# PSUM banks chosen per piece of work, and new instruction orders, in the two local-attention stages of an eight-stage kernel

## The chip, the cores and the metric

The kernel runs on the 8 cores of one Trainium2 chip. Each core computes one of 8 batch entries (512 tokens of 128 numbers) through the whole model with all weights; the cores don't talk to each other. The time is that of the slowest core, in microseconds of device time.

A core has TensorE (PE: matmuls and transposes, which write PSUM), VectorE (DVE), ScalarE (ACT), GpSimd (POOL) and SyncE, which issues the loads. PSUM has 8 banks of 128 x 512 fp32. Each engine runs its own instructions in the order in which they were written, and waits on semaphores for the others.

## What is computed

Eight blocks, each behind a layer norm, with another norm and a residual around it. The change concerns two of them, which the kernel calls l0ffn (6 layers, 16 heads, window 32) and l1ffn (2 layers, 8 heads, window 64). Both have the same layer; this is l1ffn's, cut:

```python
def _layer(x, wqkv, qs, ksc, wo, lg, lb, w1, b1, w2, b2):
    h = shift_token(x)                      # second half of the channels: the token before
    q, k, v = jnp.split(h @ wqkv, 3, axis=-1)   # heads of 64 channels
    q = l2norm(q) * qs
    k = l2norm(k) * ksc
    q, k = rotary_xpos(q, k)
    o = local_attention(q, k, v)            # windows of WINDOW tokens, each with the one before it
    x = x + o.reshape(b, n, INNER) @ wo
    h = shift_token(x)
    h = (h - mu) / jnp.sqrt(var + 1e-05) * lg + lb
    a, g = jnp.split(h @ w1 + b1, 2, axis=-1)
    h = a * jax.nn.gelu(g, approximate=False)
    x = x + h @ w2 + b2
    return x
```

## The kernel before

`local_layers` writes both stages. A layer's 512 tokens are done in 2 chunks (`NC`) of 256, so l0ffn has 12 chunks and l1ffn 4 (`CHUNKS`). A chunk has two tiles of 128 tokens (`CT`). Its work is cut into pieces, each a small function that issues a few instructions on one engine, waits ahead of them for the results that it names, and counts a semaphore up behind them:

- TensorE: `turn_input` (transposes the chunk), `project(i, u)` (u = 0 to 3: q of tile 0, k of tile 0, q and k of tile 1; in l0ffn each fills two banks), `project_values(i, m)` (V, one bank each; 8 per chunk in l0ffn, 4 in l1ffn), `turn_unit(i, u)` (transposes normed and rotated q or k), `scores(i, n)` (n = tile and group of 8 heads; 4 per chunk in l0ffn, 2 in l1ffn; two banks), `turn_probs(i, n)`, `weigh_values(i, n)` (O), `mix_heads(i, t)` (O times wo), `shift_tokens`, `turn_normed`, `gate_and_up(i, c)` (c = 0 to 2) and `down`.
- ScalarE: `keep_input`, `square`, `root` (norms of q and k), `keep_turned`, `exponent(i, n)` (8 instructions, one per head), `keep_probs`, `keep_out`, `deviation`, `keep_normed`, `gelu`, `upper_part` (the rounded half of the next layer's weights) and `fetch(i, k, function)`, one tiny activation that has the function's table loaded early.
- VectorE: `rest_of_input`, `rotate`, `norms`, `over_length`, `maximum(i, n)`, `sums(i, n)`, `keep_values(i, m)` (V out of PSUM), `add_attention`, `moments`, `normalise`, `hidden(i, c)` and, last in a chunk, `add_mlp` (line 1171).
- GpSimd: `rotated`, `unit`, `weigh(i, n)` (the probabilities times one over their sum), `split` and `tables` (the next layer's weights and tables).

The order on each engine is written out by hand as a loop over chunks, once for l0ffn (`HG == 2`) and once for l1ffn; pieces of neighbouring chunks stand interleaved. A bank is protected by the order and by waits: some pieces get a further point to wait for (`past(...)`), the end of the bank's reader. Banks have fixed roles: 0 to 3 hold q and k and, in the same pairs, the scores; 4 and 5 hold both `turn_unit` and `turn_probs`; 6 holds the turned input, O, the turned normed rows, one gate and `down`; 7 holds V, `mix_heads` and two gates.

In the compiled program `project` and `project_values` are both line 1297, and a matmul of two fp32 operands shows as two records in the trace.

Of the kernel before, what the change touches and what calls it, by code (L numbers as in the profile page):

```python
# [15 lines left out]
P = 128  # L16
# [60 lines left out]
BQ = 64  # L77
# [592 lines left out]
def local_layers(nc, C, plan, start, name, H, DEPTH, WIN):  # L670
# [48 lines left out]
    shifted = ps[:, 7, TC:2 * TC].rearrange("p (t e) -> p t e", t=CT)  # L719
# [5 lines left out]
    MLP_BANK = (7, 6, 7)  # L725
# [23 lines left out]
    def score(n):  # L749

        pair = 2 * (n % 2)
        return ps[:, pair:pair + 2, 0:4 * NK].rearrange("p b (h n) -> p b h n", n=NK)
# [12 lines left out]
    def pool(eng):  # L765
# [51 lines left out]
        if HG == 2:  # L817
            for i in range(-2, CHUNKS + 0):
                if there(i + 1):
                    unit(i + 1, 1)  # L820
                    rotated(i + 1, 0)
                    unit(i + 1, 0)
                    rotated(i + 1, 3)
                if turns(i):
                    split((i + 1) // NC, 2)
                if there(i + 1):
                    rotated(i + 1, 2)
                    weigh(i + 1, 1)
                    unit(i + 1, 3)
                    unit(i + 1, 2)  # L830
                if turns(i + 1):
                    split((i + 2) // NC, 1)
                if there(i + 1):
                    weigh(i + 1, 0)
                if turns(i + 1):
                    split((i + 2) // NC, 0)
                    tables((i + 2) // NC)
                if there(i + 1):
                    weigh(i + 1, 3)
                    weigh(i + 1, 2)  # L840
                if there(i + 2):
                    rotated(i + 2, 1)
        else:
            for i in range(0, CHUNKS + 1):
                if there(i):
                    rotated(i, 0)
                    unit(i, 0)
                    rotated(i, 1)
                    unit(i, 1)
                    rotated(i, 2)  # L850
                    unit(i, 2)
                    rotated(i, 3)
                    unit(i, 3)
                if turns(i):
                    split((i + 1) // NC, 0)
                    tables((i + 1) // NC)
                    split((i + 1) // NC, 1)
                if turns(i - 1):
                    split(i // NC, 2)
                if there(i):  # L860
                    weigh(i, 0)
                    weigh(i, 1)

    def act(eng):
        def keep_input(i, *after):
            hold(eng, after)
            at = WIN + i % NC * TC
            for k, a in enumerate((0, 64)):
                eng.wait_ge(*PE.at(i, "yT"))
                nc.scalar.activation(hT[a:a + 64, 0, at + k:at + k + TC], ps[a:a + 64, 6, 0:TC],  # L870
                                     ACT.Copy).then_inc(*A(i, "hT", k))

        def square(i, u, *after):
            hold(eng, after)
            eng.wait_ge(*PE.at(i, "qk", u))
            for hf in range(halves):
                nc.scalar.activation(sq[:, u % 2, hf * 512:(hf + 1) * 512],  # L877
                                     C.bank(2 * (u % 2) + hf), ACT.Square).then_inc(*A(i, "sq", u, hf))
# [6 lines left out]
        def keep_turned(i, u, *after):  # L885
# [4 lines left out]
            src = ps[:, 4:4 + halves, :].rearrange("p b (c n) -> p (b c) n", n=P)  # L890
# [10 lines left out]
        def keep_probs(i, n, *after):  # L901
            hold(eng, after)
            eng.wait_ge(*PE.at(i, "pT", n))
            nc.scalar.activation(pT[0:NK, n % 2], ps[0:NK, 4:6, :].rearrange("p b (h n) -> p (b h) n", n=P),  # L904
                                 ACT.Copy).then_inc(*A(i, "pT", n))

        def keep_out(i, n, *after):
# [4 lines left out]
                                 ps[:, 6, :].rearrange("p (c n) -> p c n", c=4), ACT.Copy).then_inc(*A(i, "aoT", n))  # L912
# [6 lines left out]
        def keep_normed(i, *after):  # L919
# [4 lines left out]
            nc.scalar.activation(hnT[:, :], ps[:, 6, 0:TC], ACT.Identity, bias=cols[:, 1:2],  # L924
                                 scale=cols[:, 0:1]).then_inc(*A(i, "hnT"))

        def gelu(i, c, *after):
# [3 lines left out]
            nc.scalar.activation(ge[0:m, c, :], ps[0:m, MLP_BANK[c], 0:TC], ACT.Gelu,  # L931
# [17 lines left out]
        if HG == 2:  # L949
            for i in range(-1, CHUNKS + 0):  # L950
                if there(i):
                    root(i, 2)
                    fetch(i, 0, ACT.Exp)
                    keep_probs(i, 1)
                if turns(i):
                    upper_part((i + 1) // NC, 0)
                if there(i):
                    keep_turned(i, 3)
                    keep_out(i, 1)
                    keep_turned(i, 2)  # L960
                if there(i + 1):
                    keep_input(i + 1)
                if there(i):
                    exponent(i, 3)
                    keep_probs(i, 0)
                    exponent(i, 2)
                    fetch(i, 1, ACT.Sqrt)
                if there(i + 1):
                    square(i + 1, 1)
                if there(i):  # L970
                    keep_out(i, 0)
                    keep_probs(i, 3)
                if there(i + 1):
                    square(i + 1, 0)
                if there(i):
                    keep_out(i, 3)
                    keep_probs(i, 2)
                if there(i + 1):
                    root(i + 1, 1)
                if there(i):  # L980
                    keep_out(i, 2)
                if there(i + 1):
                    square(i + 1, 3)
                    root(i + 1, 0)
                if turns(i + 1):
                    upper_part((i + 2) // NC, 1)
                if turns(i):
                    upper_part((i + 1) // NC, 2)
                if there(i + 1):
                    keep_turned(i + 1, 1)  # L990
                    root(i + 1, 3)
                if there(i):
                    deviation(i)
                    fetch(i, 2, ACT.Gelu)
                if there(i + 1):
                    square(i + 1, 2)
                if there(i):
                    keep_normed(i)
                    gelu(i, 2)
                if there(i + 1):  # L1000
                    keep_turned(i + 1, 0)
                if there(i):
                    gelu(i, 1)
                    gelu(i, 0)
                    fetch(i, 3, ACT.Exp)
                if there(i + 1):
                    exponent(i + 1, 1)
                    exponent(i + 1, 0)
                    fetch(i + 1, 4, ACT.Sqrt)
        else:  # L1010
            for i in range(-2, CHUNKS + 0):
                if there(i + 1):
                    square(i + 1, 1)
                    root(i + 1, 0)
                if there(i):
                    keep_out(i, 0)
                    keep_probs(i, 1)
                if there(i + 1):
                    root(i + 1, 1)
                    square(i + 1, 2)  # L1020
                if there(i):
                    keep_out(i, 1)
                if there(i + 1):
                    root(i + 1, 2)
                if turns(i + 1):
                    upper_part((i + 2) // NC, 0)
                if there(i + 1):
                    square(i + 1, 3)
                    keep_turned(i + 1, 0)
                if there(i):  # L1030
                    deviation(i)
                if there(i + 1):
                    keep_turned(i + 1, 1)
                if turns(i + 1):
                    upper_part((i + 2) // NC, 1)
                if there(i + 1):
                    root(i + 1, 3)
                    fetch(i + 1, 0, ACT.Gelu)
                if turns(i):
                    upper_part((i + 1) // NC, 2)  # L1040
                if there(i + 1):
                    keep_turned(i + 1, 2)
                if there(i):
                    keep_normed(i)
                    gelu(i, 0)
                    gelu(i, 1)
                if there(i + 1):
                    keep_turned(i + 1, 3)
                if there(i):
                    gelu(i, 2)  # L1050
                    fetch(i, 1, ACT.Exp)
                if there(i + 1):
# [6 lines left out]
                if there(i + 2):  # L1059
                    square(i + 2, 0)  # L1060
                if there(i + 1):
# [1635 lines left out]
```

## Time and profile before

| | us |
|---|---|
| median of three runs | 1217.04 (1216.05 to 1217.14) |
| the profiled execution | 1228.94 |
| its span, slowest core | 1227.1 |
| spans of the 8 cores | 1208.8 to 1227.1 |
| l0ffn, first to last `add_mlp` start | 217.4 to 692.2 |
| l1ffn, first to last `add_mlp` start | 845.1 to 925.6 |
| TensorE, VectorE, ScalarE, GpSimd busy | 979.7, 819.1, 664.6, 557.2 |

The profile is of one execution on core 6, the slowest. Its page has shares over the whole span, in which eight stages with different limits are mixed; so a stage is read by its own window. Rows of the timeline are merged runs of one line's instructions: start, length, engine, line, operation, what is written and read, count, and in brackets the idle time of the engine ahead of it with what ended it.

### The profile page before, as it was taken

The numbers are of one execution on the slowest core, as the hardware profiler recorded it, in microseconds if no ns is written. First come the engines' busy times: TensorE is split into PE (matmuls) and PEld (weight loads), VectorE is DVE, ScalarE is ACT, GpSimd is POOL, SyncE is SP. The second block draws the span as 40 slices with busy tenths as digits, with TensorE's granted clock in tenths as the row PEclk, the third lists the DMA queues.
The fourth block names the chain that finished last, engine by engine and source line by source line (L and its number), as shares of the span: only waits on it lengthen the run. The fifth ranks groups of instructions, "written<-read, shape, count | busy, mean of one in ns | idle before, by whom it ended". The sixth has DMA issues, their size and how long they took to land. (4 is left out here: it accounts for less than half of the span.)

```text
span 1227.1 us, 21673 instructions; the slowest of 8 cores (1208.8 to 1227.1 us)
## 1 busy us (share of the span) xinstructions
PE 979.7 (80%) x8504; PEld 740.2 (60%) x8521; DVE 819.1 (67%) x1707; ACT 664.6 (54%) x1479; POOL 557.2 (45%) x414
## 2 busy tenths in 40 slices
PE   6897579988988988998898599678878867967742
PEld 4674457766766766776675456556656655645532
DVE  3664568778677776877866454367744686588867
ACT  2543357777777777778767366357753511121231
POOL 2442255856756657657644045246511423466000
PEclk8998779999999999999999999869988867877975
DMA  7000110020020020020000300100004000000000
GB/s 223 2 1 1 39 54 2 2 89 2 2 90 1 2 90 2 17 74 1 1 2 2 132 17 1 67 1 1 1 1 151 1 0 19 1 1 1 1 0 9
DMA packets 4613, 33.91 MB, mean 28 GB/s; under 512 B 416, under 2 KB 1440, under 8 KB 2080
## 3 DMA queue, kind: packets, MB, share of 16 engines
q1 hardware_dynamic: 4512, 32.51, 8.2%
q8 instruction: 69, 1.13, 0.4%
q14 instruction: 32, 0.26, 0.1%
HBM read 32.25 MB, written 0.26 MB: 26 GB/s over the span
## 5 line engine op out<-in xcount | busy, mean ns | idle before, releaser
L800 POOL TENSOR_TENSOR l0ffn_rq<-l0ffn_rq,l0ffn_r 128x1024 f32<-128x1024 f32 x48 | 113.4, 2364 | 94.0 <-DVE l0ffn_r L1106 94.0
L1297 PE MATMUL ps<-l0ffn_wqkv_upper,l0ffn_hT 128*96 128x512 f32 (+1 forms) x384 | 134.2, 431 | 21.0 <-DVE l0ffn_va L1133 8.7
L813 POOL TENSOR_TENSOR l0ffn_pr<-l0ffn_pr,l0ffn_rec 128x768 f32<-128x768 f32 x48 | 71.4, 1488 | 106.6 <-DVE l0ffn_rec L1127 106.6
L898 ACT ACTIVATE l0ffn_pr<-ps,l0ffn_negmax 128x96 f32<-128x96 f32 x384 | 92.6, 369 | 26.1 <-DVE l0ffn_negmax L1119 26.0
L1133 DVE COPY l0ffn_va<-ps 96x512 f32<-96x512 f32 x96 | 64.0, 667 | 54.3 <-PE ps L1297 54.0
L807 POOL TENSOR_TENSOR l0ffn_rq<-l0ffn_rq,l0ffn_rn 128x1024 f32<-128x1024 f32 x48 | 90.9, 1903 | 9.4 <-DVE l0ffn_rn L1114 8.5
L943 ACT ACT_TABLE_LOAD x72 | 92.4, 1283 | 1.3
L1297 PEld LDWEIGHTS ps<-l0ffn_wqkv_upper,l0ffn_hT 128*96 128x96 f32 (+1 forms) x384 | 59.1, 180 | 38.4 <-DVE l0ffn_va L1133 11.6
L1297 PE MATMUL ps<-l0ffn_wqkv_lower,l0ffn_hT 128*128 128x512 f32 (+1 forms) x192 | 77.0, 401 | 0.0
L1324 PE MATMUL ps<-ident,l0ffn_rq 128*128 128x128 f32 x384 | 51.3, 277 | 19.2 <-ACT l0ffn_pT L904 13.7
L284 PE MATMUL ps<-ones,ident 128*128 128x128 f32 x288 | 46.3, 337 | 23.9 <-DVE bn_st L231 23.9
L1102 DVE TENSOR_TENSOR l0ffn_rq<-ps,l0ffn_tables_scaled 128x1024 f32<-128x1024 f32 x48 | 57.7, 1202 | 11.3 <-ACT l0ffn_squares L877 11.3
L1369 PE MATMUL ps<-l0ffn_pT,l0ffn_va 96*64 96x64 f32 x1536 | 55.3, 225 | 8.0 <-ACT l0ffn_pT L904 8.0
L1106 DVE TENSOR_TENSOR l0ffn_r<-ps,l0ffn_tables_scaled 128x512 f32<-128x512 f32 x96 | 61.3, 679 | 0.0
L1369 PEld LDWEIGHTS ps<-l0ffn_pT,l0ffn_va 96*64 96x64 f32 x1536 | 48.7, 138 | 20.8 <-ACT l0ffn_pT L904 13.4
L877 ACT ACTIVATE l0ffn_squares<-ps 128x512 f32<-128x512 f32 x96 | 51.7, 592 | 17.2 <-PE ps L1297 17.1
L1324 PEld LDWEIGHTS ps<-ident,l0ffn_rq 128*128 128x128 f32 x384 | 43.7, 142 | 27.7 <-ACT l0ffn_pT L904 19.3
L284 PEld LDWEIGHTS ps<-ones,ident 128*128 128x128 f32 x288 | 44.9, 250 | 25.0 <-issue 25.0
L1088 DVE TENSOR_REDUCE l0ffn_n_or_least<-l0ffn_squares 128x16 f32<-128x1024 f32 x48 | 58.0, 1208 | 0.0
L454 POOL TENSOR_TENSOR l0attn_pr<-l0attn_pr,l0attn_rec 128x512 f32<-128x512 f32 x32 | 33.3, 1041 | 53.8 <-DVE l0attn_rec L537 53.7
L1119 DVE TENSOR_REDUCE l0ffn_negmax<-ps 128x8 f32<-128x768 f32 x48 | 45.7, 952 | 15.7 <-PE ps L1346 15.0
L227 ACT ACTIVATE bn_ve<-bn_mv,eps 128x4 f32<-128x4 f32 x16 | 4.8, 297 | 93.8 <-DVE bn_mv L235 93.8
(460 smaller groups left out, 2636.8 us busy)
## 6 DMA issues: line engine op xcount, KB each, us to landing
weights<-in_l0ffn_qkv SPq DMA_DIRECT2D x6, 1600.0 KB, 8.1
weights<-in_l0ffn_rest SPq DMA_DIRECT2D x6, 1049.0 KB, 6.6
weights<-in_l2ffn SPq DMA_DIRECT2D x1, 2288.0 KB, 10.7
weights<-in_l3attn SPq DMA_DIRECT2D x1, 2209.0 KB, 18.0
weights<-in_l2attn SPq DMA_DIRECT2D x1, 1990.0 KB, 8.5
weights<-in_l0attn SPq DMA_DIRECT2D x1, 1712.0 KB, 10.3
weights<-in_l1ffn_qkv SPq DMA_DIRECT2D x2, 832.0 KB, 9.8
weights<-in_l1ffn_rest SPq DMA_DIRECT2D x2, 793.0 KB, 11.5
```

The lines of the kernel that those rows point to most:

```text
L284: nc.tensor.matmul(C.ps[:, 0, 0:P], C.ident[:, :], C.ones[:, :], start=True, stop=True)
L800: nc.gpsimd.tensor_tensor(rq[:, u], rq[:, u], r2[:, u % 2], ALU.add).then_inc(*G(i, "rot", u))
L807: nc.gpsimd.tensor_tensor(v, v, rn[:, u % 2, :].unsqueeze(2).to_broadcast([P, H, E]), ALU.mult).then_inc(*G(i, "unit", u))
L813: nc.gpsimd.tensor_tensor(pr[:, n % 4], pr[:, n % 4], rec[:, n % 4, :].unsqueeze(2).to_broadcast([P, 8, NK]), ALU.mult).then_inc(*G(i, "pr ...
L898: nc.scalar.activation(pr[:, n % 4, h, :], score(n)[:, h // 4, h % 4, :], ACT.Exp, bias=nm[:, n % 4, h:h + 1]).then_inc(*A(i, "exp", n, h))
L943: nc.scalar.activation(early[:, k:k + 1], C.ones[:, 0:1], function).then_inc(*A(i, "early", k))
L1088: nc.vector.tensor_reduce(n2_or_least[:, x, :, 0], sq[:, x, :].rearrange("p (h e) -> p h e", h=H), AX, ALU.add).then_inc(*V(i, "n2sum", u))
L1106: last = nc.vector.tensor_tensor(dst[:, :, a:a + E // 2], banks[:, :, b:b + E // 2], sn[:, a:a + E // 2].unsqueeze(1).to_broadcast([P, H, ...
L1133: nc.vector.tensor_copy(va[0:NK, j, hf * 512:(hf + 1) * 512], C.bank(7, NK)).then_inc(*V(i, "va", m))
L1297: product = nc.tensor.matmul(out, hT[:, part, at:at + n], w[:, col:col + 512], start=(k == 0), stop=(k == 2))
L1324: product = nc.tensor.transpose(ps[:, 4 + c // 4, c % 4 * P:(c % 4 + 1) * P], rq[:, u, c * P:(c + 1) * P], C.ident[:, :])
L1369: product = nc.tensor.matmul(ps[r:r + 64, 6, o:o + BQ], va[0:NK, 2 * t + b, v:v + E], pT[0:NK, n % 2, h % 2 * 4 + h // 2, b * BQ:(b + 1) * ...
```

## The change

Banks are no longer tied to roles. A table, one for l0ffn and one for l1ffn, gives each piece the bank that it uses: the four projections, turned units, the pieces of V, scores, turned probabilities, O and gates each have entries of their own. The pieces read their bank from it. The orders on all four compute engines are written anew for both stages, with the waits that the new sharing of banks needs. The pieces themselves, their shapes and their number are the same. In l0ffn `fetch` stands four times per chunk where it stood five times; in l1ffn three times in both. Nothing outside `local_layers` is touched.

```diff
-    MLP_BANK = (7, 6, 7)
+    if HG == 2:
+        bank = dict(yT=3, qk=(0, 6, 0, 2), qkT=(2, 4, 0, 2), V=(7, 6, 6, 5, 1, 7, 4, 2), S=(2, 0, 6, 4),
+                    pT=(0, 2, 4, 4), O=(0, 7, 6, 5), mix=7, hnT=5, gate_up=(7, 4, 5), down=4)
+    else:
+        bank = dict(yT=3, qk=(2, 7, 6, 5), qkT=(3, 0, 7, 2), V=(6, 3, 2, 1), S=(4, 0),
+                    pT=(0, 2), O=(4, 2), mix=4, hnT=4, gate_up=(6, 0, 3), down=7)
...
         def keep_out(i, n, *after):
...
-                                 ps[:, 6, :].rearrange("p (c n) -> p c n", c=4), ACT.Copy).then_inc(*A(i, "aoT", n))
+                                 ps[:, bank["O"][n], :].rearrange("p (c n) -> p c n", c=4), ACT.Copy).then_inc(*A(i, "aoT", n))
...
     def pe(eng):
...
             for i in range(-2, CHUNKS + 0):
...
-                if there(i + 1):
-                    project(i + 1, 0, past(A, i, "exp", 2, 7))
...
+                if there(i + 1):
+                    turn_probs(i + 1, 1, past(V, i + 1, "va", 7))
+                if there(i + 2):
+                    project(i + 2, 0, past(A, i + 1, "aoT", 0), past(V, i + 1, "va", 4))
+                if there(i + 1):
+                    turn_probs(i + 1, 2, past(A, i + 1, "exp", 3, 7))
+                if there(i + 2):
+                    project(i + 2, 3, past(A, i + 1, "pT", 1))
```

Two places of the new orders. The first is TensorE in l0ffn, around `project(1, 0)` (rows with 128x512, two matmuls with the upper and one with the lower half of the weights for each of its two banks). Rows with 96x128 are `turn_probs`, rows with 64x64 `weigh_values`, 128x128 from `l0ffn_aoT` is `mix_heads`. Before, `turn_probs(0, 3)` stands ahead of the projection, and `weigh_values(0, 3)`, `turn_probs(0, 2)` and `mix_heads(0, 0)` behind it:

```order
L1356 MATMUL ps<-ident,l0ffn_pr 96x128 x8
L1297 MATMUL ps<-l0ffn_wqkv_upper,l0ffn_hT 128x512 x2
L1297 MATMUL ps<-l0ffn_wqkv_lower,l0ffn_hT 128x512
L1297 MATMUL ps<-l0ffn_wqkv_upper,l0ffn_hT 128x512 x2
L1297 MATMUL ps<-l0ffn_wqkv_lower,l0ffn_hT 128x512
L1369 MATMUL ps<-l0ffn_pT,l0ffn_va 64x64 x16
L1356 MATMUL ps<-ident,l0ffn_pr 96x128 x8
L1381 MATMUL ps<-weights,l0ffn_aoT 128x128 x8
```

After, `turn_probs(0, 1)`, then `project(1, 0)`, `turn_probs(0, 2)` and `project(1, 3)`:

```order
L1352 MATMUL ps<-ident,l0ffn_pr 96x128 x8
L1292 MATMUL ps<-l0ffn_wqkv_upper,l0ffn_hT 128x512 x2
L1292 MATMUL ps<-l0ffn_wqkv_lower,l0ffn_hT 128x512
L1292 MATMUL ps<-l0ffn_wqkv_upper,l0ffn_hT 128x512 x2
L1292 MATMUL ps<-l0ffn_wqkv_lower,l0ffn_hT 128x512
L1352 MATMUL ps<-ident,l0ffn_pr 96x128 x8
L1292 MATMUL ps<-l0ffn_wqkv_upper,l0ffn_hT 128x512 x2
```

The three projections of the next chunk move close together, ahead of most of this chunk's weighting, and `project(1, 0)` now stands behind the wait for `keep_out(0, 0)`.

The second place is ScalarE in l0ffn, around the exponents of a chunk's second half (`l0ffn_pr`, x8 per `exponent`). `ACT_TABLE_LOAD` with `l0ffn_early` is a `fetch`, `l0ffn_pT` is `keep_probs`, `l0ffn_aoT` is `keep_out`. Before:

```order
L943 ACT_TABLE_LOAD
L943 ACTIVATE l0ffn_early<-ones 128x1
L904 ACTIVATE l0ffn_pT<-ps 96x1024
L892 ACTIVATE l0ffn_kT<-ps 128x8x128
L911 ACTIVATE l0ffn_aoT<-ps 128x4x128
L892 ACTIVATE l0ffn_qT<-ps 128x8x128
L870 ACTIVATE l0ffn_hT<-ps 64x256 x2
L898 ACTIVATE l0ffn_pr<-ps,l0ffn_negmax 128x96 x8
L904 ACTIVATE l0ffn_pT<-ps 96x1024
L898 ACTIVATE l0ffn_pr<-ps,l0ffn_negmax 128x96 x8
L943 ACT_TABLE_LOAD
```

After:

```order
L947 ACT_TABLE_LOAD
L947 ACTIVATE l0ffn_early<-ones 128x1
L896 ACTIVATE l0ffn_qT<-ps 128x8x128
L896 ACTIVATE l0ffn_kT<-ps 128x8x128
L908 ACTIVATE l0ffn_pT<-ps 96x1024
L874 ACTIVATE l0ffn_hT<-ps 64x256 x2
L902 ACTIVATE l0ffn_pr<-ps,l0ffn_negmax 128x96 x16
L947 ACT_TABLE_LOAD
L947 ACTIVATE l0ffn_early<-ones 128x1
L881 ACTIVATE l0ffn_squares<-ps 128x512 x2
L915 ACTIVATE l0ffn_aoT<-ps 128x4x128
```

The two exponents are now next to each other, no copy of O stands ahead of them any more, and behind them come the load of the square root's table, the next chunk's first squares and the copy of this chunk's first O.

## Rows read from the trace of the kernel before

**Rows 1.** The page's head: the span.

```profile
span 1227.1 us, 21673 instructions; the slowest of 8 cores (1208.8 to 1227.1 us)
```

**Rows 2.** Ten chunks of l0ffn: busy us (instructions) by engine, PEclk, DMA share, GB/s.

```profile
217.42:656.26 438.84, 387.99 (x4423) 301.06 (x4421) 326.69 (x582) 337.05 (x745) 278.14 (x166) 1.00 0.08 26
```

**Rows 3.** Lines of `add_mlp` and `add_attention`: count, duration, first and last start.

```profile
L1171 DVE TENSOR_TENSOR y<-l0ffn_yb,ps x12: 355/357/422, 217.4 to 692.2; 128x256 f32<-128x256 f32 x12
L1171 DVE TENSOR_TENSOR y<-l1ffn_yb,ps x4: 420/422/422, 845.1 to 925.6; 128x256 f32<-128x256 f32 x4
...
L1139 DVE TENSOR_TENSOR l0ffn_yb<-y,ps x12: 420/422/422, 200.4 to 681.5; 128x256 f32<-128x256 f32 x12
```

**Rows 4.** Timeline of VectorE: the eleventh `add_mlp` of l0ffn.

```profile
656.26 0.36 DVE L1171 TENSOR_TENSOR y<-l0ffn_yb,ps 128x256 f32<-128x256 f32 x1
```

**Rows 5.** TensorE's waits in those ten chunks: total us, times, longest us.

```profile
PE ps L1324 <- ACT l0ffn_pT L904: 12.4, 10, 1.3
PE ps L1401 <- DVE nb L1157: 9.0, 10, 0.9
PE ps L1297 <- DVE l0ffn_va L1133: 7.2, 10, 0.7
```

**Rows 6.** Timeline of TensorE in a steady chunk: turned probabilities, a projection, a weighting.

```profile
408.62 1.03 PE L1356 MATMUL ps<-ident,l0ffn_pr 128*96 128x128 f32 x8
409.41 0.71 PE L1297 MATMUL ps<-l0ffn_wqkv_upper,l0ffn_hT 128*128 128x512 f32 x2
...
411.56 1.15 PE L1369 MATMUL ps<-l0ffn_pT,l0ffn_va 96*64 96x64 f32 x32 [0.53 <-ACT l0ffn_pT L904]
```

**Rows 7.** Timeline of VectorE in the same chunk: one `maximum`.

```profile
404.15 0.94 DVE L1119 TENSOR_REDUCE l0ffn_negmax<-ps 128x8 f32<-128x768 f32 x1
```

**Rows 8.** Timeline of ScalarE in the same chunk: exponent, table load, squares, copy of O.

```profile
405.71 1.92 ACT L898 ACTIVATE l0ffn_pr<-ps,l0ffn_negmax 128x96 f32<-128x96 f32 x8
407.65 1.28 ACT L943 ACT_TABLE_LOAD   x1
...
409.06 1.07 ACT L877 ACTIVATE l0ffn_squares<-ps 128x512 f32<-128x512 f32 x2
410.01 0.60 ACT L911 ACTIVATE l0ffn_aoT<-ps 128x512 f32<-128x512 f32 x1
```

**Rows 9.** Timeline of TensorE in l0ffn's front, at half clock: two projections' starts.

```profile
142.09 1.20 PE L1297 MATMUL ps<-l0ffn_wqkv_upper,l0ffn_hT 128*128 128x512 f32 x2 [2.58 <-DVE l0ffn_hT L1080]
...
144.79 1.05 PE L1297 MATMUL ps<-l0ffn_wqkv_upper,l0ffn_hT 128*128 128x512 f32 x2
```

**Rows 10.** Long waits of TensorE, and stretches around them (cores 0 and 6 second).

```profile
153.51 1.09 PE L1324 MATMUL ps<-ident,l0ffn_rq 128*128 128x128 f32 x8 [3.24 <-POOL l0ffn_rq L807]
...
148.20:158.30 10.10, 4.19 (x21) 2.98 (x21) 9.33 (x17) 4.10 (x9) 8.57 (x4) 1.00 0.00 0
...
685.04 0.44 PE L1401 MATMUL ps<-ident,nb 128*128 128x128 f32 x2 [2.10 <-DVE nb L1157]
...
683.00:696.00 13.00, 8.90 (x40) 6.83 (x41) 4.42 (x18) 7.03 (x12) 0.00 (x0) 0.74 0.00 1
...
683.00:696.00 13.00, 8.01 (x52) 6.49 (x53) 6.37 (x27) 7.03 (x12) 0.00 (x0) 1.00 0.18 59
...
901.53 0.74 PE L1297 MATMUL ps<-l1ffn_wqkv_upper,l1ffn_hT 128*128 128x512 f32 x2 [1.78 <-DVE l1ffn_va L1133]
...
902.50:905.90 3.40, 2.95 (x11) 2.43 (x11) 2.02 (x3) 1.45 (x3) 1.63 (x2) 0.50 0.00 0
```

**Rows 11.** Timeline of ScalarE and TensorE in l1ffn: input, exponent, wait before a projection.

```profile
873.33 0.78 ACT L870 ACTIVATE l1ffn_hT<-ps 64x256 fp32r<-64x256 f32 x2 [0.60 <-PE ps L1291]
874.14 2.18 ACT L898 ACTIVATE l1ffn_pr<-ps,l1ffn_negmax 128x128 f32<-128x128 f32 x8
...
874.83 0.74 PE L1297 MATMUL ps<-l1ffn_wqkv_upper,l1ffn_hT 128*128 128x512 f32 x2 [1.53 <-DVE l1ffn_va L1133]
```

**Rows 12.** The page: table loads that `fetch` asks for.

```profile
L943 ACT ACT_TABLE_LOAD x72 | 92.4, 1283 | 1.3
```

More of the change, by code:

```diff
@@ L817, in pool @@
         if HG == 2:
-            for i in range(-2, CHUNKS + 0):
-                if there(i + 1):
[L820 to L823, printed above, removed]
+            for i in range(-1, CHUNKS + 0):
+                if there(i):
+                    weigh(i, 3)
                 if turns(i):
@@ L951, in act @@
                 if there(i):
[L952 to L960, printed above, removed]
+                    keep_probs(i, 0)
                 if there(i + 1):
@@ L1002, in act @@
-                if there(i):
                     gelu(i, 1)
[L1004 to L1040, printed above, removed]
@@ L1178, in dve @@
         if HG == 2:
[L1179 to L1202 removed]
+            for i in range(-2, CHUNKS - 1):
                 if there(i + 2):
@@ new lines, in pe @@
+                if there(i + 2):
+                    project(i + 2, 3, past(A, i + 1, "pT", 1))
+                if there(i + 1):
+                    weigh_values(i + 1, 1, past(V, i + 2, "sin", 1))
+                    turn_probs(i + 1, 3, past(A, i + 1, "pT", 2))
+                    weigh_values(i + 1, 2)
+                if there(i + 2):
+                    project(i + 2, 2, past(V, i + 2, "sin", 0))
+                if there(i + 1):
+                    weigh_values(i + 1, 3)
+                    mix_heads(i + 1, 0)
+        else:
+            for i in range(0, CHUNKS + 2):
+                if there(i - 2):
+                    down(i - 2)
@@ L1492, in pe @@
                 if there(i - 1):
[L1493 removed]
+                    turn_probs(i - 1, 1, past(V, i, "sin", 0))
+                    weigh_values(i - 1, 0)
+                    weigh_values(i - 1, 1)
+                    mix_heads(i - 1, 0)
                 if there(i):
[L1495 to L1498 removed]
@@ L1499, in pe @@
-                if there(i):
-                    project(i, 2, past(V, i, "sin", 0))
-                if there(i - 1):
-                    turn_probs(i - 1, 1)
-                    mix_heads(i - 1, 0, past(V, i - 1, "va", 3))
-                    weigh_values(i - 1, 1)
-                if there(i):
-                    project(i, 3, past(V, i, "sin", 1))
+                    turn_unit(i, 0)
                 if there(i - 1):
```

390 lines of the change are left out of this document (204 added, 186 removed).

## The prediction

> **What bounds the kernel now.** First the length of one step, then who is busiest in it, then what it waits for. The two local-attention stages work in chunks of 256 tokens, and `add_mlp` ends a chunk, so its starts are the milestones [rows 3, 4]: stage l0ffn ends its 12 chunks from 217.4 to 692.2 us, and from the first to the eleventh (656.26) a chunk takes 438.84 / 10 = 43.88 us. l1ffn has 4 chunks, (925.6 - 845.1) / 3 = 26.8 us each. In the steady stretch of l0ffn the granted clock is 1.00 and TensorE is busy 387.99 of 438.84 us [rows 2]: 38.8 us per chunk of work and 5.1 us of waiting. No other engine has more: ScalarE 33.7, VectorE 32.7, GpSimd 27.8. So TensorE sets the pace but for its waits, each about 1.3 us or less, in ten places or so. The largest, 12.4 us in ten chunks, is `turn_unit` (L1324) standing until `keep_probs` (L904) has emptied banks 4 and 5, which both kinds of turning use; the projections of V wait for VectorE's copy out of bank 7 (7.2 us), the only bank they have [rows 5]. These are waits for a bank, and they are what the change can take. The rest of the program (1227.1 us of span [rows 1] without these stages) is untouched.
>
> **The change, part by part.** No piece of work is added or dropped except table loads of ScalarE: 60 by hand in place of 72, one less in each of the 12 chunks of l0ffn. A load is 1.28 us [rows 12], or 1.5 with its small activation, but ScalarE is idle for 10 us of every chunk (43.9 less 33.7), so I count this at nothing by itself. It counts where a load lies on the path (below). The floor is a chunk without any wait, 38.8 us. To see what remains above it I follow the new orders by hand through one chunk, with durations from the rows of before.
>
> The new orders leave one large wait. TensorE has `project(c+1,0)` in banks 0 and 1, and bank 0 holds the product O of `weigh_values(c,0)`. So it waits for `keep_out(c,0)`, which on ScalarE stands behind `exponent(c,3)`, a table load and `square(c+1,1)`. The ring that this closes:
>
> From the start of `project(c+1,0)` TensorE runs everything except `weigh_values(.,0)`, one projection and one `turn_probs` until the end of `scores(.,3)`: 38.8 less (1.09 + 1.56 + 0.9) = 35.3 us [rows 2, 6]. Then `maximum(.,3)` on VectorE, 0.94 [rows 7] and 0.1 for two hand-overs; `exponent(.,3)`, 1.95; the table load until the square can start, 409.06 - 407.63 = 1.43; the squares until the copy can start, 0.95; the copy, 0.60; a hand-over, 0.05 [rows 8]. That is 6.0, together 41.3, and I take 41.4. TensorE has 3.5 us of work in those 6.1 and waits 2.6 us, once per chunk.
>
> Does anything else in the 35.3 us run wait? The walk, in us from the start of `project(c+1,0)`, each piece of TensorE with its end: projection 1.6, `turn_probs(2)` 2.5, projection 4.0, `weigh_values(1)` 5.1, `turn_probs(3)` 6.0, `weigh_values(2)` 7.1, projection 8.6, `weigh_values(3)` 9.7, `mix_heads` 11.6, `turn_unit(1)` 12.5, `mix_heads` 14.4, `turn_unit(0)` 15.3, V 16.2, `shift_tokens` 16.8, `scores(1)` 18.1, V 18.9, `scores(0)` 20.2, V 21.0, `turn_normed` 21.2, two of V 22.9, `turn_unit(2)` 23.8, three `gate_and_up` 26.8, `turn_unit(3)` 27.7, V 28.5, `down` 30.0, `turn_probs(0)` 30.9, V 31.7, `turn_input` 31.8, `scores(2)` 33.1, V 33.9, `scores(3)` 35.2. On the other engines the pieces that these ask for are ready at 16.6 (`keep_turned(0)`, asked for at 16.8 by `scores(1)`), 20.4 (`normalise`, at 21.0), 26.9 (`hidden(0)`, at 27.7), 28.0 (`hidden(1)`, at 28.5), 29.9 and 30.9 (`keep_turned(2)` and `(3)`, behind the last Gelu and the load of Exp; at 30.0 and 30.9). So the second half of the turned units lands level with TensorE's need of it; `scores(1)` has 0.2 us to spare, `down` 0.5, `turn_normed` 0.6, V after `turn_unit(3)` 0.8; all others over 1 us. GpSimd's splits and tables of the next layer (7.8 us in every second chunk, the same work as now) fall between `weigh(.,1)` and `weigh(.,2)`, and end 0.1 us after it could start, with 4 us before TensorE asks for that result. So the steady chunk goes from 43.88 to 41.4: 2.5 less, ten times, 25 us.
>
> Front and end of l0ffn. With the three projections no longer bound to two pairs of banks and `split(2)` moved ahead of the scores, the same walk brings the first `add_mlp` to 216.5 instead of 217.4: 0.9 us. The last chunk goes from 656.3 to 692.2, 36.0, now; of it, the part from `add_attention` (681.5) to the last add, 10.7, stays [rows 3, 4]. In the new order `exponent(11,3)` ends 7.9 us after the start of the eleventh add, and from there a table load, copies of O and of turned probabilities, the last three weightings and both `mix_heads` take 11.2, so the last add starts at 7.9 + 11.2 + 10.7 = 29.8, and 6.2 us are gone. l0ffn in all: 25 + 0.9 + 6.2 = 32.1 us.
>
> l1ffn. Its ring is `scores(.,1)`, `down`, `turn_input`, `keep_input`, `exponent(.,1)` and the load behind it [rows 11]. By the same walk a chunk takes 26.4 in place of 26.7 to 27.3; with 0.85 us won in the front, the last chunk's `scores(.,1)` come 2.0 us earlier. The last chunk itself takes 2.3 us less, because the projections of V that now stand between `down` and the last weightings are done before. Together 4.3 us.
>
> **The price of the one wait.** At full clock the sum is 32.1 + 4.3 = 36.4 us. But a wait of 2.6 us is longer than any in the steady stretch, where the longest is 1.3 [rows 5] and the clock stays at 1.00 [rows 2]. What the rows show of longer ones is mixed. The clock fell to half (1.2 GHz) behind 1.78 us of idling and another 0.45 in l1ffn's last chunk, and was back at 1.00 3.4 us later; it fell around a wait of 2.10, with smaller ones beside it, at the end of l0ffn on core 0 and five others, and stayed on cores 1 and 6; it stayed at 1.00 from 148.2 to 158.3 us with a wait of 3.24 in between, in the front [rows 10]. At half clock a projection into two banks takes 144.79 - 142.09 = 2.70 us against 411.56 - 0.53 - 409.41 = 1.62 [rows 6, 9], a factor of 1.7, so 3.4 us at it lose 1.4 us, on the path. Bounds per chunk are 0 and 1.4. I take three waits in five, 0.84 us: 11 x 0.84 = 9.2 in l0ffn, and 1.5 in l1ffn, whose wait before the projections grows from 1.53 [rows 11] to 2.0.
>
> A rule of the Trainium skill speaks against this kind of change: the page "TensorE: Matmul & The Clock Gate", section "A second HAM failure mode: psum-queue depth-cycling", says that a TensorE that idles briefly between groups while it cycles through PSUM banks makes its clock swing between the two levels. The trace before disagrees as far as short waits go: ten of them per chunk, and the clock at 1.00 for ten chunks [rows 2, 5]. The slower rival below is this rule applied to the long wait.
>
> **The sum.** 36.4 - 9.2 - 1.5 = 25.7 us. The profiled execution took 1228.94 us (span 1227.1), so 1203.2; the three timed runs have a median of 1217.04, 0.990 of it, so the forecast is 1217.04 - 25.4 = 1191.6.
>
> **The rivals.**
> *The clock never falls* in these waits. For it: 3.24 us passed in the front, and TensorE is dense on both sides of the new wait. Then 36.4 x 0.99 off: 1181.
> *It falls at every one*: 36.4 - 15.4 - 3 = 18.0: 1199.2. For it: six of eight cores at 2.10 us.
> *The waits come back elsewhere.* There are pieces with 0 to 0.5 us to spare, and each bank now has several users, so a late copy holds up work that it did not touch before. With 1 us more per chunk at such places, 14 us on the forecast: 1205. Against it: the pieces' durations vary by under 0.1 us over ten chunks.
> *No change*: the new waits take back all. The built order shows that TensorE's, ScalarE's and VectorE's orders did move, so this needs 25 us of losses that happen to match: 1215 to 1219.
> *Slower, by the clock.* After a fall TensorE falls behind, the other engines wait for it, hand over late, and it idles again, so the clock swings several times per chunk instead of once. Place: the run behind `project(c+1,0)`. Price 1.4 us per low stretch. It decides from 36.4 / (11 x 1.4) = 2.4 such stretches per chunk; with three it is 46 - 36 + 3 = 13 us more: 1230. Against it: behind the wait come 35 us of TensorE work almost without a pause.
>
> **How the numbers follow.** Forecast 1191.6: 0.36. Never falls, 1181: 0.26. Falls every time, 1199: 0.14. Waits elsewhere, 1205: 0.11. No change: 0.05. Slower, 1230: 0.08. A measurement of this kernel can tell about 0.2%, 2.4 us, from no change. Faster by more than that are the first four, 0.87; same 0.05; slower 0.08. The range takes in the first four with a margin of 3 us at either end for the walk's rounding: 1178 to 1208, some 0.84.
>
> **What would show each step.** In the profile after: starts of `add_mlp` in l0ffn 41.4 us apart where the clock is 1.00 (with falls, 42.2 on average); TensorE's busy time in ten chunks still 388 us at full clock; one wait of about 2.6 us before the projections, released by `l0ffn_aoT`, and hardly any by `l0ffn_va` or `l0ffn_pT`; dips of the granted clock to 0.50, about seven in the steady part of l0ffn on a core. l1ffn's steps at 26.4 to 27. I am wrong if steps are above 43, if another release carries more than 1 us per chunk, if pieces of TensorE take other durations beside their new neighbours, or if the clock dips more than once per chunk.

## The result, and the profile after

| | before | after |
|---|---|---|
| median of four timed runs, us | 1216.84 | 1182.75 |
| their range | 1216.05 to 1217.14 | 1182.15 to 1183.37 |
| profiled execution, us | 1228.94 | 1182.85 |

The ratio is 0.9721, with a 95% interval from 0.9704 to 0.9738: 34.1 us faster, where 25.4 were forecast. A second comparison, on another chip, gave 0.9715 (0.9661 to 0.977). In some runs, of before, of after and of most other kernels here, some pairs of cores have a granted clock of 0.81 for about 130 us, mostly behind l0ffn, and end some 11 to 16 us later. Core 6, whose page of before was read for the prediction, is such a core; cores 0, 1 and 4 are not. Traces are therefore compared on cores without it, and by stretches. The view of spans by core, of before and of after:

```profile
core 0: 1209.5 us, clock 0.918
core 1: 1216.2 us, clock 0.916
...
core 4: 1208.8 us, clock 0.924
...
core 6: 1227.1 us, clock 0.899
```

```profile
core 0: 1180.4 us, clock 0.903
...
core 4: 1181.1 us, clock 0.905
...
core 6: 1179.1 us, clock 0.906
```

The mean clock fell on core 0 (0.918 to 0.903), and cores 0 and 4 are 28 to 29 us faster all the same. The time is that of the slowest core, and there the cores also drew together: without the 0.81 clock they span 1208.8 to 1216.2 us in before and 1176.8 to 1181.1 in after. The slowest core of before among them, core 1, takes 290.6 us behind l1ffn, where core 0 takes 284.3 with the same code. From slowest to slowest it is 35.1 us, which fits the 34.1; some 5 of them are this spread, and no gain of a stage. The stretches of core 0, from the starts of the first `turn_input` of each stage and of its `add_mlp` in both traces, with the change that the prediction had for each (its clock price put where it belongs):

| stretch of core 0, us | before | after | change | predicted |
|---|---|---|---|---|
| up to l0ffn's first `turn_input` | 138.3 | 140.0 | +1.7 | 0 |
| from there to the first `add_mlp` | 78.7 | 79.6 | +0.9 | -0.9 |
| ten chunks, to the eleventh | 438.7 | 411.1 | -27.6 | -16.6 |
| the last chunk | 37.9 | 33.4 | -4.5 | -5.4 |
| to l1ffn's first `turn_input` | 97.3 | 97.7 | +0.4 | 0 |
| l1ffn, to its last `add_mlp` | 134.4 | 131.3 | -3.1 | -2.8 |
| the rest of the program | 284.3 | 287.4 | +3.1 | 0 |

The first stretch, whose code is the same, lasts 137 to 142 us from core to core in all these kernels, so its +1.7 says nothing. The steady stretch gave 11 us more than forecast, front and last chunk less, and what l1ffn gave, the rest of the program took back. The line of `add_mlp` and the ten chunks in after (core 4, whose page it is), which answer to [rows 3] and [rows 2]:

```profile
L1172 DVE TENSOR_TENSOR y<-l0ffn_yb,ps x12: 368/369/423, 220.3 to 665.0; 128x256 f32<-128x256 f32 x12
L1172 DVE TENSOR_TENSOR y<-l1ffn_yb,ps x4: 422/422/422, 816.4 to 893.9; 128x256 f32<-128x256 f32 x4
```

```profile
220.29:631.56 411.27, 385.65 (x4423) 312.77 (x4421) 327.02 (x582) 319.49 (x724) 276.86 (x164) 0.97 0.08 28
631.56:665.03 33.47, 26.06 (x298) 20.96 (x295) 9.22 (x22) 19.11 (x38) 4.41 (x3) 0.85 0.01 2
```

The waits of TensorE in the ten chunks. Before there are eight kinds, 80 waits in all, of which [rows 5] has the three largest; the other five are

```profile
PE ps L1409 <- ACT l0ffn_hnT L924: 6.7, 10, 0.7
PE ps L1369 <- ACT l0ffn_pT L904: 5.3, 10, 0.5
PE ps L1297 <- DVE l0ffn_hid L1164: 4.8, 10, 0.5
PE ps L1409 <- DVE l0ffn_hid L1164: 2.1, 10, 0.2
PE ps L1340 <- ACT l0ffn_qT L892: 2.0, 10, 0.2
```

and after there is one kind:

```profile
PE ps L1292 <- ACT l0ffn_aoT L915: 24.6, 10, 2.5
```

All waits but one are gone, and that one is the one that was walked out: ten times, 2.46 us, before `project(c+1,0)`, released by the copy of O. Its ring on ScalarE and its end on TensorE, in the timelines of the two engines (fourth chunk):

```profile
307.56 3.99 ACT L902 ACTIVATE l0ffn_pr<-ps,l0ffn_negmax 128x96 f32<-128x96 f32 x16 [1.38 <-DVE l0ffn_negmax L1119]
311.56 1.28 ACT L947 ACT_TABLE_LOAD   x1
...
312.97 1.07 ACT L881 ACTIVATE l0ffn_squares<-ps 128x512 f32<-128x512 f32 x2
313.92 0.60 ACT L915 ACTIVATE l0ffn_aoT<-ps 128x512 f32<-128x512 f32 x1
```

```profile
311.07 1.04 PE L1352 MATMUL ps<-ident,l0ffn_pr 128*96 128x128 f32 x8
314.57 0.73 PE L1292 MATMUL ps<-l0ffn_wqkv_upper,l0ffn_hT 128*128 128x512 f32 x2 [2.46 <-ACT l0ffn_aoT L915]
```

From the end of the exponents (311.55) to the projection are 3.02 us; the walk had 1.43 + 0.95 + 0.60 + 0.05 = 3.03. Windows of a chunk without a fall of the clock, of one with it, and of the fall itself:

```profile
303.60:343.60 40.00, 37.44 (x444) 30.45 (x443) 32.58 (x59) 31.50 (x73) 30.54 (x20) 1.00 0.12 42
343.60:385.30 41.70, 39.14 (x445) 31.72 (x443) 32.91 (x60) 32.66 (x74) 25.28 (x13) 0.96 0.08 28
355.00:358.40 3.40, 3.40 (x13) 2.73 (x12) 2.87 (x6) 1.55 (x3) 1.79 (x1) 0.50 0.02 7
```

A step is 40.0 us at full clock, not 41.4, and 41.6 with a fall; the clock falls in seven of the ten, each once.

### The profile page after: what moved, and what is told of

Read it like the earlier page. It is cut to its first block and busy times, and to the rows that moved or that the text cites. A ratio compares the mean times of both kernels' runs of the same rounds, so it can differ in the third digit from the quotient of the medians.

```text
span 1181.1 us, 21749 instructions; the slowest of 8 cores (1176.8 to 1181.1 us)
## 1 busy us (share of the span) xinstructions
PE 961.3 (81%) x8521; PEld 748.0 (63%) x8521; DVE 817.4 (69%) x1707; ACT 646.0 (55%) x1456; POOL 559.8 (47%) x414
## 5 line engine op out<-in xcount | busy, mean ns | idle before, releaser
L1292 PE MATMUL ps<-l0ffn_wqkv_upper,l0ffn_hT 128*96 128x512 f32 (+1 forms) x384 | 140.3, 448 | 38.1 <-ACT l0ffn_aoT L915 27.1
L1292 PEld LDWEIGHTS ps<-l0ffn_wqkv_upper,l0ffn_hT 128*96 128x96 f32 (+1 forms) x384 | 62.7, 188 | 57.0 <-ACT l0ffn_aoT L915 29.9
L1292 PE MATMUL ps<-l0ffn_wqkv_lower,l0ffn_hT 128*128 128x512 f32 (+1 forms) x192 | 80.4, 419 | 0.0
L284 PE MATMUL ps<-ones,ident 128*128 128x128 f32 x288 | 46.7, 339 | 24.6 <-DVE bn_st L231 24.6
L908 ACT ACTIVATE l0ffn_pT<-ps 96x1024 f32<-96x1024 f32 x48 | 48.9, 1022 | 19.9 <-PE ps L1352 19.9
L1352 PE MATMUL ps<-ident,l0ffn_pr 128*96 128x128 f32 x384 | 56.0, 294 | 2.9 <-POOL l0ffn_pr L818 1.8
```

The costliest lines, as they stand in the source:

```text
L284: nc.tensor.matmul(C.ps[:, 0, 0:P], C.ident[:, :], C.ones[:, :], start=True, stop=True)
L1292: product = nc.tensor.matmul(out, hT[:, part, at:at + n], w[:, col:col + 512], start=(k == 0), stop=(k == 2))
L1352: product = nc.tensor.transpose(ps[0:NK, bank["pT"][n] + h // 4, h % 4 * P:(h % 4 + 1) * P], pr[:, n % 4, h, :], C.ident[:, :])
```

## The experiments

Eleven kernels followed, each with one edit or a few, and the changed kernel ran once more beside them. Fillers are matmuls of 128x128 into a bank that is free there, whose product nobody reads.

**The two halves.** l0ffn as changed, l1ffn with the banks and orders of before:

```diff
-        bank = dict(yT=3, qk=(2, 7, 6, 5), qkT=(3, 0, 7, 2), V=(6, 3, 2, 1), S=(4, 0),
-                    pT=(0, 2), O=(4, 2), mix=4, hnT=4, gate_up=(6, 0, 3), down=7)
+        bank = dict(yT=6, qk=(0, 2, 0, 2), qkT=(4, 4, 4, 4), V=(7, 7, 7, 7), S=(0, 2),
+                    pT=(4, 4), O=(6, 6), mix=7, hnT=6, gate_up=(7, 6, 7), down=6)
```

> l0ffn as changed, l1ffn with the banks and orders of before: one half of the change alone. In the profile after, l1ffn (end of l0ffn to the last add_mlp) is 4.5 us shorter than before on core 6. Theory: the halves add, since l1ffn starts only when l0ffn has ended: 1182.8 + 4.5 = 1187.3 us, 0.976 of before. Rival: the stages overlap at their seam (weights, tables, the granted clock carried over), and the halves don't add: off from 1187.3 by more than 3 us.

It took 0.9714 of before (0.9516 to 0.9912), too wide an interval to tell the two theories apart. Core 7, without the 0.81 clock, has 1182.7 us, with l1ffn's stretch at 134.5 where after has 131.2. Its fastest run took 1188.01 us, close to the 1187.3 of the theory. The other half alone:

> The other half alone: l0ffn with the banks and orders of before, l1ffn as changed. The stretch from l1ffn's first turn_input to its last add_mlp was 131.2 us in after (all cores), 134.3 to 135.6 in before (seven cores) and 131.5 on the eighth; with l0ffn new and l1ffn old 134.5 and 131.5; with l1ffn new behind a shorter l0ffn 135.2. Theory A (l1ffn's part is worth 3.3 us of its own): 131.2 here on most cores, against 134.3 in before on this chip. Theory B (it is worth some 0.6 to 1 us, and the rest is where the low stretches of the clock happen to fall): 133 to 135 on most cores.

It took 1.0005 of before (0.9975 to 1.0035): no difference. The stretch is 131.1 us on core 0 and 131.3 on core 5, and 135.0 on the other six, and the two lengths differ in the front and in the last chunk, with other low stretches of the clock there. That the clock makes the difference is likely, as the code is the same; no run shows it alone. The windows from l1ffn's first to its last `add_mlp` in this kernel, on core 0 and on core 1:

```profile
844.42:921.89 77.47, 63.63 (x604) 50.84 (x604) 48.79 (x113) 52.12 (x116) 29.55 (x22) 0.91 0.00 1
```

```profile
848.43:927.51 79.08, 64.59 (x604) 52.20 (x604) 48.79 (x112) 52.14 (x116) 29.55 (x22) 0.89 0.00 1
```

Before has 80.5 there on core 0, and 78.8 on core 4. What l1ffn wins between its adds is partly lost in its front and partly behind it: the rest of the program takes 287 us on cores 0 and 5 and 283 on core 1. So theory B holds, and behind the old l0ffn the new l1ffn gives nothing that reaches the end. Nearly all of the gain is l0ffn's. Whether l1ffn's half is worth something behind the new l0ffn stays open: the fastest run without it was 1188.01 us against 1182.15 to 1183.37 for after, on another chip.

**The ring through ScalarE, made shorter.**

```diff
                     exponent(i, 3)
-                    fetch(i, 0, ACT.Sqrt)
+                    keep_out(i, 0)
                 if there(i + 1):
                     square(i + 1, 1)
                 if there(i):
-                    keep_out(i, 0)
+                    fetch(i, 0, ACT.Sqrt)
```

> After, with ScalarE's order in l0ffn changed in three pieces: keep_out(i,0), square(i+1,1) and then the load of the square root's table, where it was load, square, keep_out. Theory (the ring through exponent(3), load, squares and copy of O sets the step): keep_out ends 2.4 us earlier, and TensorE's wait of 2.46 us before project(i+1,0) goes to about 0.1. The next thing that is late is the copy of turned probabilities behind the load (project(i+1,3) waits 0.9 us), so a step goes from 40.0 to 38.5 us, and to 39.4 in every second chunk, where the copy of the next layer's weights stands there too: 12 us less over l0ffn at full clock. No wait is over 1 us, so the clock should no longer fall to half in the steady part, where it fell seven times in ten at 1.6 us: 11 to 13 us more. 1182.8 - 12 - 12 = 1159 us. Rival A (the clock falls by the pattern of TensorE's work, not by the wait): 1171. Rival B (the wait is set by something else that ends with the copy): 1180 to 1184. A step below 38.8 us at full clock would also show that the 38.8 us of TensorE's work per chunk that I took for a floor is too high.

Cores 0, 1, 4 and 5 took 1157.6 to 1159.3 us, the sum of the theory; 0.9561 of before (0.952 to 0.9602). Ten chunks and TensorE's waits in them, core 0:

```profile
215.79:607.49 391.70, 377.33 (x4423) 304.90 (x4421) 326.68 (x582) 316.68 (x724) 276.50 (x164) 1.00 0.09 29
```

```profile
PE ps L1292 <- ACT l0ffn_pT L908: 13.4, 10, 1.8
```

Steps are 38.67 and 39.67 by turns, and so are the waits, 0.9 and 1.8 us, now before `project(i+1,3)`; the clock stays at 1.00. Next, the third copy of weights (`upper_part`, in every second chunk) and the copy of turned probabilities go ahead of the load too:

```diff
-                if there(i):
-                    fetch(i, 0, ACT.Sqrt)
                 if turns(i):
                     upper_part((i + 1) // NC, 2)
                 if there(i):
                     keep_probs(i, 1)
+                    fetch(i, 0, ACT.Sqrt)
```

> After, with ScalarE's order in l0ffn: both exponents of the second half, keep_out(i,0), square(i+1,1), the copy of the next layer's third weights, keep_probs(i,1), and only then the load of the square root's table. In the run with the copy of O ahead of the load, steps were 38.7 and 39.7 us by turns at a granted clock of 1.00; the wait left was 0.9 us before project(i+1,3), for keep_probs(i,1) behind the load. Here the load stands behind that too. Theory (TensorE's own work is 37.6 us per chunk, since each wait of before also cost about 0.12 us of draining and refilling, which I had counted as work): steps of 37.7, and 38.7 in every second chunk, where the weights' copy delays square(i+1,0): 10 us less than that run, 31 less than after; cores without disturbance, 1157 to 1159 us there and 1177 to 1181 in after, come to 1147 to 1150. Rival (the floor is 38.8 us, as I predicted): steps stay at 38.7 or above, and 1155 or more.

It took 0.9421 of before (0.9322 to 0.9519); cores 2 to 7 took 1144.7 to 1149.5 us. Ten chunks and waits, core 2:

```profile
213.92:596.99 383.07, 376.53 (x4423) 304.87 (x4421) 325.86 (x582) 316.58 (x724) 276.17 (x164) 1.00 0.09 30
```

```profile
PE ps L1351 <- ACT l0ffn_pT L908: 4.3, 10, 0.6
PE ps L1291 <- ACT l0ffn_pT L908: 1.3, 5, 0.3
```

Steps are 37.8 and 38.8 by turns, so every second one is a whole microsecond below what I had called the floor. The same 4423 records, at the same clock, keep TensorE busy for 376.53 us, against 387.99 in [rows 2]. The rival is out.

**The ring, made longer.**

```diff
                     fetch(i, 0, ACT.Sqrt)
+                    fetch(i, 4, ACT.Exp)
+                    fetch(i, 5, ACT.Sqrt)
```

> After, with two more table loads (and their small activations) between exponent(i,3) and square(i+1,1) of l0ffn, 3.0 us in all: the one wait is more than doubled, 2.46 to about 5.5 us. Theory (this stretch of ScalarE lies wholly on the path): steps of 43.0 us, 11 to 12 times 3.0 = 33 to 36 us more at full clock. If a longer wait makes the clock fall every time at the same price, another 5 us: 1216 to 1224. Rival A (there is slack behind the wait, and only a part of the 3.0 shows): below 1205. Rival B (the clock stays low the longer, the longer the wait is): above 1228.

Ten chunks and the wait, core 0:

```profile
221.86:666.81 444.95, 389.03 (x4423) 315.12 (x4421) 327.08 (x581) 348.90 (x764) 277.01 (x164) 0.95 0.07 26
```

```profile
PE ps L1294 <- ACT l0ffn_aoT L915: 55.0, 10, 5.5
```

The wait is 5.5 us, as worked out, and the clock falls in every chunk: 44.5 us per step, 43.0 + 1.5. The whole took 1.007 of before (1.0009 to 1.0132), and cores without the 0.81 clock 1220.7 to 1224.0. Both rivals are out: all of the 3.0 us shows, and a fall lasts 3.4 us as in after, but for the first two chunks, which have 6.8 us at half clock.

**The price of the clock.**

```diff
+                if there(i + 2) and i + 1 >= 0:
+                    hold(eng, [past(V, i + 1, "va", 4)])
+                    for _ in range(20):
+                        nc.tensor.matmul(ps[:, 1, 0:P], C.ident[:, :], C.ones[:, :], start=True, stop=True)
                 if there(i + 2):
                     project(i + 2, 0, past(A, i + 1, "aoT", 0), past(V, i + 1, "va", 4))
```

> After, with 20 matmuls of 128x128 that nobody reads, about 2.1 us, put into TensorE's one wait per chunk, ahead of project(i+1,0). Theory: the wait is what makes the clock fall; filled, the clock stays at 1.00 in the steady part, every step is 40.0 us instead of 40.0 or 41.6, and seven or eight falls at 1.6 us are saved: 1170 to 1172 us. Rival (the clock falls whatever TensorE does in the wait): 1182 to 1184, with as many low stretches as after. If the fillers are longer than the wait, steps of 40.0 plus the excess.

The fillers ran 4.2 us instead of 2.1 (such a matmul is two records), so each step is 41.75 us, 1.7 above 40.0. But no step has a fall, and the clock is at 1.00 in all ten:

```profile
220.41:638.27 417.86, 416.89 (x4823) 349.30 (x4821) 327.08 (x582) 318.83 (x724) 277.20 (x164) 1.00 0.08 28
```

So it is the wait that brings the clock down, and the rival is out, though the time missed the 1170 to 1172 that were expected, since the fillers were longer than the wait. In time it is 0.9795 of before (0.9741 to 0.9848); its cores without the 0.81 clock took 1186.8 to 1192.4 us, more than after's. With half of them, and with fillers in the six waits of the last chunk:

> After, with 10 matmuls that nobody reads in the one wait of each chunk of l0ffn (20 of them ran 4.2 us in the run before, longer than the wait, so half of it: 2.1 us), and 3 to 9 in each of the six waits of the last chunk. Theory: the clock stays at 1.00 through all chunks; steps of 40.0 us in all ten (after: 41.1 on average), and a last chunk of 29 us where after has 33.4 (two low stretches). Cores without disturbance at 1163 to 1166 us, 15 less than after. Rival (the last chunk's 33.4 us are longer waits, not the clock): it stays above 32.

It took 0.9619 of before (0.9591 to 0.9647). Ten chunks, and the last one, core 0:

```profile
215.27:615.59 400.32, 397.00 (x4623) 327.70 (x4621) 326.39 (x581) 318.46 (x724) 276.57 (x164) 1.00 0.08 29
615.59:645.67 30.08, 28.91 (x362) 25.05 (x359) 9.21 (x22) 19.02 (x38) 4.42 (x3) 1.00 0.01 2
```

Cores 0 and 1 took 1160.8 and 1162.6 us. With work that nobody needs in the waits, ten chunks take 10.7 us less than in after, and the last 3.3 less. The front, 79.6 in after, is 77.9 here, since the first of the long waits lies in it.

> As the run with 10 matmuls in the wait, but with 4 (0.85 us), so that TensorE's wait before project(i+1,0) is 1.6 us. Theory (the clock falls the more often, the longer TensorE idles): between the two, steps of 40.0 with a low stretch in none to three of ten chunks, against seven in after: 0 to 5 us more than the run with 10. Rival (any wait of more than a microsecond is enough): steps of 41.1 on average, as after.

It took 0.9617 of before (0.9585 to 0.9649). Ten chunks, again at 1.00, and the wait left, core 6:

```profile
216.34:616.69 400.35, 383.64 (x4503) 314.31 (x4501) 326.38 (x582) 318.39 (x724) 276.61 (x164) 1.00 0.08 29
```

```profile
PE ps L1292 <- ACT l0ffn_aoT L915: 15.7, 10, 1.6
```

In l0ffn's steady chunks a wait of 1.6 us gave no fall in ten, one of 2.5 seven, one of 5.5 ten. The length of one wait is not the whole condition, though. In l1ffn, in after on core 4, a wait of 1.88 us with one of 0.61 just before it brought the clock down:

```profile
816.97 0.41 PE L1286 MATMUL ps<-ident,y 128*128 128x128 f32 x2 [0.61 <-DVE y L1172]
819.26 1.19 PE L1292 MATMUL ps<-l1ffn_wqkv_upper,l1ffn_hT 128*128 128x512 f32 x2 [1.88 <-DVE l1ffn_hT L1080]
```

```profile
819.20:822.60 3.40, 3.34 (x8) 2.70 (x9) 1.59 (x3) 3.17 (x8) 1.66 (x2) 0.51 0.00 0
```

And 3.24 us in the front of before left it up [rows 10]. Last, the order without the wait, with fillers in l0ffn's last chunk and ahead of l1ffn's first projection:

> The ScalarE order without the long wait, and matmuls that nobody reads in the six waits of l0ffn's last chunk and, 8 of them (1.7 us), ahead of project(i,0) in l1ffn. Against the same order without them: last chunk of l0ffn 29 us in place of 32.4 to 33; l1ffn, if its waits of 2 us cost clock as in l0ffn, shorter by 1.4 us per low stretch saved, some 4 us. 1140 to 1143 us on cores without disturbance. Rival: l1ffn's time is set by VectorE and ScalarE there, and doesn't change.

l0ffn's last chunk is 30.06. In l1ffn no stretch is low between the first and the third add any more (core 0), but the two steps there stay at 26.7 us, and the whole stretch at 134.7 to 135.0 on seven cores: the rival holds. It took 0.9448 of before (0.937 to 0.9526).

**Banks or orders?** Seven pieces of V in one bank, with the waits that this needs (the table and two of the waits shown):

```diff
-        bank = dict(yT=3, qk=(0, 6, 0, 2), qkT=(2, 4, 0, 2), V=(7, 6, 6, 5, 1, 7, 4, 2), S=(2, 0, 6, 4),
+        bank = dict(yT=3, qk=(0, 6, 0, 2), qkT=(2, 4, 0, 2), V=(6, 6, 6, 6, 1, 6, 6, 6), S=(2, 0, 6, 4),
...
-                    project_values(i + 1, 1)
+                    project_values(i + 1, 1, past(V, i + 1, "va", 3))
...
-                    project_values(i + 1, 2, past(V, i + 1, "va", 1))
+                    project_values(i + 1, 2, past(V, i + 1, "va", 0))
```

> After, with seven of the eight pieces of V in l0ffn in one bank (6) in place of five banks, each with a wait for the copy of the piece before; the orders are the same but for one exchange on VectorE (the copies of pieces 6 and 0, so that they come in TensorE's order). Theory (what the change took were bank waits, and the orders alone can't do without the banks): following the order by hand with the durations of after, TensorE waits 0.3, 0.4, 0.8 and 0.9 us ahead of V pieces and 0.7 ahead of scores(i,2), and the step goes from 40.0 to 43.2 at full clock, nearly the 43.8 of before; with falls of the clock 43.2 to 44.8, 32 to 40 us more in l0ffn. Rival (the orders carry the gain, V's banks don't matter much): below 41.5.

Ten chunks and the waits, core 0:

```profile
223.56:667.58 444.02, 393.88 (x4423) 311.68 (x4421) 328.38 (x581) 320.30 (x724) 276.44 (x164) 0.97 0.07 26
```

```profile
PE ps L1292 <- ACT l0ffn_aoT L915: 24.8, 10, 2.5
PE ps L1292 <- DVE l0ffn_va L1133: 18.8, 40, 0.8
PE ps L1336 <- DVE l0ffn_va L1133: 5.6, 10, 0.6
```

Steps are 43.3 at full clock and 44.9 with a fall, and its fastest run took 1233.9 us. V's banks alone, taken back, cost 3.3 us of the 3.8 that a step had won: the new orders are fast only with them. The other way round, the new banks under the old orders, was not run.

**The changed kernel again, and the best parts together.**

> The changed kernel itself, beside the next three on one chip. Its own stretches should repeat: from the first to the eleventh add_mlp of l0ffn 409.5 to 411.3 us, l1ffn 131.2. The stretch behind l1ffn, whose code is the same in all these kernels, took 283 to 288 us on most cores so far and 298 to 301 on others, in before, in the ScalarE order without the wait and in the fillers' run alike; there the granted clock stood at 0.81 for some 130 us. If that is a matter of chip and run, this kernel shows 298 to 301 on some cores too, and 1183 to 1196 us.

It took 0.9715 of before (0.9661 to 0.977), 1199.13 us in the median. Its stretches repeat (411.2, 131.2), and four cores have the 0.81 clock for over 120 us, so that goes with chip and run.

> The best of the runs so far put together: ScalarE's order with the copy of O, the squares and the copy of turned probabilities ahead of the table load, and matmuls that nobody reads in the six waits of l0ffn's last chunk. Expected by the stretches already seen: first add_mlp 75.8 us behind the first turn_input, 383.0 from the first to the eleventh, 30.1 for the last: 31 to 35 us less than after in the same stretches. On cores without the 0.81 clock behind l1ffn 1143 to 1148 us.

It took 0.942 of before (0.9362 to 0.9479) on the same chip, so about 0.970 of after; its fastest run took 1150.39 us, the cores without the 0.81 clock 1144.3 and 1146.8. The last chunk is 30.05 at 1.00. It beats both kernels, and the order without fillers (1151.81 at best, on another chip) can't be told from it.

## Why the prediction came out as it did

The forecast was 1191.6, the range 1178 to 1208, and the time 1182.75: in the range, 9 us below the forecast. The time lies nearest to the rival in which the clock never falls (1181), but its condition did not hold; it fell more often than I took. That the forecast came out so close is in part luck: errors of size went against each other, and some 5 us of the 34.1 are the spread between cores, which stands in no term of the sum.

- **The walk.** The one long wait, its place, its releaser and its length (2.6 forecast, 2.46 measured) were right, and so was the ring: 2.4 us off its ScalarE part and this wait was gone, 3.0 us on it and every step was 3.0 longer.
- **TensorE's work, 38.8 us per chunk, was mis-sized; it is 37.7.** The step "38.8 less (1.09 + 1.56 + 0.9) = 35.3" failed by that. Busy time was read off [rows 2] as work, and some of it belongs to the waits: 388.0 with 80 waits in ten chunks, 376.5 with 15, for the same records at the same clock, is 0.18 us per wait. The kernel with one V bank against after, 50 waits more at the same number of falls (core 0 of both): 393.9 - 385.5 = 8.4, 0.17 each. The time shows it too: 24.6 us more of waiting and these 8.4 are the 33.0 that its ten chunks take longer. The traces show where it sits, in the end of the last matmul ahead of a wait, which elsewhere lies under the next matmul ([rows 6]: a turning takes 1.03 us to its end, and its follower starts after 0.79). Over all waits these last matmuls hold TensorE longer than their like elsewhere by 12.4 us in before (80 waits), 10.8 with one V bank (60) and 2.7 in the order without the long wait (15). That is 9.7 of the 11.5 us between before and that order; the rest is open. Seven waits fewer per chunk are 1.2 us, and the step was 1.4 us shorter than walked. In ten chunks: 14 us.
- **The clock's price was too low.** Taken: six falls in ten at 1.4 us. Measured: seven at about 1.55, so 411.06 - 400.32 = 10.7 us in ten chunks instead of 8.4, then 1.7 in the front, where I had none, and 3.3 in the last chunk, which I had put at 0.84: 15.7 us in l0ffn instead of 9.2.
- **Front and last chunk** were right at full clock: 77.9 against 78.7 (0.8 of the 0.9 us), and 30.1 for 29.8; only the clock kept the first from showing.
- **l1ffn was wrong in effect.** 4.3 less 1.5 us were forecast, and 3.1 stand in the stretch, but the rest of the program took them back, and its change alone makes no difference to the program. Its clock price of 1.5 was wrong too: steps don't change when the stretches at half clock go.
- **Rivals.** It falls at every one: seven of ten. Waits elsewhere: none over 0.11 us on TensorE besides the one. Slower by a clock that swings several times per chunk: one fall per chunk at most in the steady part.

The Trainium skill, page "TensorE: Matmul & The Clock Gate", section "A second HAM failure mode: psum-queue depth-cycling", ties the swinging clock to short idle times between groups while banks are cycled. Here eight short waits per chunk over fixed banks (the prediction says ten), and none to two short ones over freely chosen banks, both ran at 1.00; in the steady chunks what made it swing was one wait of 2.5 us, and cycling through all eight banks did not.

## What to carry to other kernels

Busy time of TensorE is not a floor: each wait adds something to it that goes when the wait goes (here 0.17 us), so a plan with fewer waits can be faster than its idle time says. When a rearrangement leaves one long wait, follow what stands in the releasing engine's queue ahead of the releasing piece: a table load and two squares that the piece doesn't need, put behind it, were worth 19 us in ten chunks, over half of it by the clock. For a long wait can cost TensorE its clock as well as its length: here one of 2.5 us did in most chunks and one of 1.6 in none. Cheap fillers in it show that price separately. And where the time is that of the slowest core, compare the cores one by one before a gain is put down to a stage.

## What the runs showed that I had not expected

The same wait of 2.46 us, in the same place of the same order, brought the clock down in six or seven chunks of ten and left it up in the others, on every core and in both profiled runs of the kernel. And the level of 0.81: cores 2, 3, 6 and 7 in before, 0 and 1 in the order without the wait, behind l0ffn both times; in the kernel with one V bank cores 6 and 7 have it inside l0ffn too, where their ten chunks take 453 us instead of 444. In the changed kernel's second run, spans by core:

```profile
core 0: 1179.7 us, clock 0.906
core 1: 1178.3 us, clock 0.903
core 2: 1197.3 us, clock 0.879
core 3: 1194.3 us, clock 0.883
```

and a stretch of its core 2, at that level throughout:

```profile
681.50:763.00 81.50, 79.36 (x503) 50.37 (x503) 33.40 (x112) 45.48 (x104) 33.28 (x32) 0.81 0.02 4
```

In the profiled runs two neighbouring cores always have this long stretch together, and never only one. The Trainium skill, page "TensorE: Matmul & The Clock Gate", section "Seeing it yourself", describes a limit on current that takes a whole die to 13/16 once three of its cores run dense matmuls; the level agrees, but here it took cores 2 and 3 and left 0 and 1 of the same die.
